# Linear attention in one kernel of six stages: features in row-tile pairs, key sums in column tiles, and the next sequence's key projections placed among the query features

### Which function is being tuned?

```python
def _elu1(x):
    return jnp.where(x > 0, x + 1.0, jnp.exp(x))
...
qkv = x @ w_qkv
q, k, v = jnp.split(qkv, 3, axis=-1)
q, k, v = (to_heads(q), to_heads(k), to_heads(v))
q_proj = _elu1(jnp.einsum('bhnd,hdf->bhnf', q, proj_matrix))
k_proj = _elu1(jnp.einsum('bhnd,hdf->bhnf', k, proj_matrix))
kv = jnp.einsum('bhnf,bhnd->bhfd', k_proj, v)
attn = jnp.einsum('bhnf,bhfd->bhnd', q_proj, kv)
k_sum = k_proj.sum(axis=2)
z = 1.0 / (jnp.einsum('bhnf,bhf->bhn', q_proj, k_sum) + 1e-08)
attn = attn * z[..., None]
out = attn.transpose(0, 2, 1, 3).reshape(b, n, d)
return out @ w_out + b_out
```

### What does the change do?

A feature pair is two products of 64 rows each, in the upper and the lower half of TensorE's rows, into two banks; a key pair is one tile of 128 tokens, of 2 x 2 such products with 256 columns. The key sums are made per pair of heads instead of per four: two products of 34 columns of weights and 128 columns of features stand in two column tiles of one bank. The turned sums are four transposes instead of eight. The next sequence's transposes and its four key projections are placed after named pairs of query features; its query and value projections follow the attending units, two after each. VectorE's layer norm of the next sequence is cut into two parts and starts earlier. The diff, cut to its core:

```diff
-        GROUP = QUAD * FEAT
+        RT2 = 2
+        R64 = P // RT2
+        PAIR_V = 2 * V1
+        KV_ROWS = R64 + PAIR_V
...
-        xT = sb("xT", [P, KC, CHUNK])
+        xT = sb("xT", [P, HB, KC, CHUNK])
...
-        kvT = sb("kvT", [P, HEADS // QUAD, GROUP])
+        kvT = sb("kvT", [P, PAIRS // 2, 2 * FEAT])
...
-        K_UNITS = BT * KC
-        UNITS = K_UNITS + HB * PAIRS
+        K_PAIRS = BT
+        Q_PAIRS = HB * PAIRS // RT2
...
+        T_AFTER = {K_PAIRS: 0, K_PAIRS + 3: 1}
+        KEYS_AFTER = {K_PAIRS + 1: 0, K_PAIRS + 2: 1, K_PAIRS + 4: 2, K_PAIRS + 5: 3}
+        SUMS_AFTER = {K_PAIRS + 1: 0, K_PAIRS + 2: 1, K_PAIRS + 3: 2, K_PAIRS + 4: 3}
+        KV_AFTER = K_PAIRS + 6
+        KEYS = [("k", h, c) for h in range(HB) for c in range(KC)]
+        REST = [(what, h, c) for h in range(HB) for what in ("q", "v") for c in range(KC)]
...
             def feature(b, u):
-                if u < K_UNITS:
-                    into = k_feat[:, u // KC, (u % KC) * CHUNK:(u % KC + 1) * CHUNK]
+                p, r = divmod(u, RT2)
+                if p < K_PAIRS:
+                    into = k_feat[:, p, :].rearrange("p (c r f) -> p c r f", c=KC, r=RT2)[:, :, r, :]
+                    source = psF[:, u % FS, :].rearrange("p (c f) -> p c f", c=KC)
+                    power = exped[:, u % FS, :].rearrange("p (c f) -> p c f", c=KC)
                 else:
-                    h, pair = divmod(u - K_UNITS, PAIRS)
-                    into = q_feat[:, pair, h * CHUNK:(h + 1) * CHUNK]
+                    h, q = divmod(p - K_PAIRS, PAIRS // RT2)
+                    c, j = divmod(q, PAIRS // RT2 // KC)
+                    into = q_feat[:, c * (PAIRS // KC) + r * RT2 + j, h * CHUNK:(h + 1) * CHUNK]
+                    source, power = psF[:, u % FS, :], exped[:, u % FS, :]
                 dve.wait_ge(exp_ready, b * UNITS + (u + 1 + FS))
-                nc.vector.scalar_tensor_tensor(into, psF[:, u % FS, :], 0.0, exped[:, u % FS, :], ALU.max, ALU.add).then_inc(psF_free, 1)
+                nc.vector.scalar_tensor_tensor(into, source, 0.0, power, ALU.max, ALU.add).then_inc(psF_free, 1)
...
                 for u in range(UNITS):
-                    if u == K_UNITS // 2 and more:
+                    if more and u == 2:
                         norm.statistics(dve, b + 1, 0)
-                    if u == K_UNITS and more:
-                        layer_norm(b + 1)
+                    if more and u == RT2 * K_PAIRS - 4:
+                        dve.wait_ge(norm.rstd_ready, b + 2)
+                        layer_norm(b + 1, 0)
+                    if more and u == RT2 * K_PAIRS + 2:
+                        layer_norm(b + 1, 1)
...
             def body(b, more):
-                half_units = UNITS // 2
-                for u in range(UNITS):
-                    if on_act(u):
-                        act.wait_ge(feat_done, b * UNITS + (u + 1))
-                        act.wait_ge(exp_ready, b * UNITS + (u + 1))
-                        nc.scalar.activation(negative[:, u % FS, :], psF[:, u % FS, :], ACT.Relu, scale=-1.0).then_inc(neg_act, 1)
-                        act.wait_ge(neg_act, b * half_units + (u // 2 + 1))
-                    else:
-                        act.wait_ge(neg_dve, b * half_units + (u // 2 + 1))
-                    act.wait_ge(psF_free, b * F_USES + (u + 1))
-                    nc.scalar.activation(exped[:, u % FS, :], negative[:, u % FS, :], ACT.Exp, scale=-1.0 if on_act(u) else 1.0).then_inc(exp_ready, 1)
-                    if u == K_UNITS + 11:
-                        copy_kvT(b, 0)
-                copy_kvT(b, 1)
+                for p in range(FEAT_PAIRS):
+                    for r in range(RT2):
+                        exponential(b, RT2 * p + r)
+                    if more and p in T_AFTER:
+                        copy_xT(b + 1, T_AFTER[p])
+                    if more and p in KEYS_AFTER:
+                        i = KEYS_AFTER[p]
+                        copy_proj(b + 1, i, *KEYS[i], 1)
+                    if p == KV_AFTER - 1:
+                        copy_kvT(b)
...
+                    if more:
+                        for i in (2 * o, 2 * o + 1):
+                            copy_proj(b + 1, len(KEYS) + i, *REST[i], i % 2)
...
-            def sums(b, group, used):
-                if group % 2 == 0:
-                    pe.wait_ge(slot_free[group // 2], used + 1)
-                if group == 0:
-                    pe.wait_ge(psF_free, b * F_USES + (K_UNITS + FS))
-                for t in range(BT):
-                    last = nc.tensor.matmul(psQ[0:QUAD * V1, group // 2, (group % 2) * GROUP:(group % 2 + 1) * GROUP],
-                                            v_one[:, t, group * QUAD:(group + 1) * QUAD, :].rearrange("p h v -> p (h v)"),
-                                            k_feat[:, t, group * GROUP:(group + 1) * GROUP], start=t == 0, stop=t == BT - 1)
-                if group % 2 == 1:
-                    last.then_inc(kvT_done, 1)
...
+            def features(b, p):
+                rows = [slice(r * R64, (r + 1) * R64) for r in range(RT2)]
+                slots = [(RT2 * p + r) % FS for r in range(RT2)]
+                pe.wait_ge(psF_free, b * F_USES + (RT2 * p + RT2))
+                if p < K_PAIRS:
+                    half = HEADS * FEAT // KC // RT2
+                    for c in range(KC):
+                        for r in range(RT2):
+                            last = nc.tensor.matmul(psF[:, slots[r], c * half:(c + 1) * half], kT[rows[r], c, p * P:(p + 1) * P],
+                                                    proj_diag[rows[r], c, r * half:(r + 1) * half], start=True, stop=True, skip_group_check=True)
+                            if c == KC - 1:
+                                last.then_inc(feat_done, 1)
+                else:
+                    h, q = divmod(p - K_PAIRS, PAIRS // RT2)
+                    c, j = divmod(q, PAIRS // RT2 // KC)
+                    for r in range(RT2):
+                        cols = slice((r * RT2 + j) * P, (r * RT2 + j + 1) * P)
+                        nc.tensor.matmul(psF[:, slots[r], :], proj_diag[rows[r], c, cols], qT[rows[r], c, h * CHUNK:(h + 1) * CHUNK],
+                                         start=True, stop=True, skip_group_check=True).then_inc(feat_done, 1)
+            def sums(b, k, used):
+                if k == 0:
+                    pe.wait_ge(slot_free[0], used + 1)
+                    pe.wait_ge(psF_free, b * F_USES + (RT2 * K_PAIRS + FS))
+                for t in range(BT):
+                    for m in range(2):
+                        pair = 2 * k + m
+                        last = nc.tensor.matmul(psQ[m * R64:m * R64 + PAIR_V, 0, k * P:(k + 1) * P],
+                                                v_one[:, t, 2 * pair:2 * pair + 2, :].rearrange("p h v -> p (h v)"),
+                                                k_feat[:, t, pair * P:(pair + 1) * P], start=t == 0, stop=t == BT - 1, skip_group_check=True)
+                if k == SUMS - 1:
+                    last.then_inc(sums_done, 1)
...
-                for u in range(UNITS):
-                    pe.wait_ge(psF_free, b * F_USES + (u + 1))
-                    if u < K_UNITS:
-                        t, c = divmod(u, KC)
-                        nc.tensor.matmul(psF[:, u % FS, :], kT[:, c, t * P:(t + 1) * P], proj_diag[:, c, :], start=True, stop=True).then_inc(feat_done, 1)
-                    else:
-                        h, pair = divmod(u - K_UNITS, PAIRS)
-                        c, m = divmod(pair, PAIRS // KC)
-                        nc.tensor.matmul(psF[:, u % FS, :], proj_diag[:, c, m * P:(m + 1) * P], qT[:, c, h * CHUNK:(h + 1) * CHUNK], start=True, stop=True).then_inc(feat_done, 1)
-                    if u >= K_UNITS + 4 and (u - K_UNITS) % 3 == 0:
-                        sums(b, (u - K_UNITS) // 3 - 2, used)
...
+                for p in range(FEAT_PAIRS):
+                    features(b, p)
+                    if more and p in T_AFTER:
+                        transposes(b + 1, T_AFTER[p], turned)
+                        turned = turned + 1
+                    if p in SUMS_AFTER:
+                        sums(b, SUMS_AFTER[p], used[0])
+                    if more and p in KEYS_AFTER:
+                        project(b + 1, *KEYS[KEYS_AFTER[p]], 1, used[1])
+                        used[1] = used[1] + 1
+                    if p == KV_AFTER:
+                        turn_sums(b, turned)
+                used[0] = used[0] + 1
                 pe.wait_ge(kv_ready, b * 8 + 8)
                 for o in range(O_UNITS):
-                    h, c = divmod(o, KC)
-                    pe.wait_ge(psF_free, b * F_USES + (UNITS + 2 * o + 2 if o else UNITS + FS))
-                    for part, left in ((1, k_sum), (0, kv)):
-                        for q in range(4):
-                            last = nc.tensor.matmul(psF[q * 32:(q + 1) * 32, (UNITS + 2 * o + part) % FS, :], left[:, c * 4 + q, :],
```

(158 more changed lines are left out.)

22 lines of the change are left out of this document (7 added, 15 removed).

### What does the profiler show before the change?

The page is one execution under the profiler, slowest core; times in us unless marked ns, Lnnn a source line. Parts: engine busy times, 40 slices in busy tenths (PEclk is TensorE's granted clock), DMA queues, the critical chain, the costliest instruction groups (busy, mean ns, idle before and its releaser), DMA issues. The chain is left out here.

```text
span 3587.9 us, 109837 instructions
## 1 busy us (share of the span) xinstructions
PE 3200.2 (89%) x44034; PEld 1943.1 (54%) x44036; DVE 2503.4 (70%) x5307; ACT 2074.2 (58%) x3153; POOL 1105.7 (31%) x1378
## 2 busy tenths in 40 slices
PE   3695899999999999999999999999944978789978
PEld 1574555555655555655555655555523756444446
DVE  6412787888788788688878787878845128465567
ACT  2121487887588788578878767878821211344421
POOL 1522333333333333333333333333313335100015
PEclk7698999999999999999999999999976989899989
DMA  4333000000000000000000000000032340000001
GB/s 150 89 76 71 1 3 3 1 1 4 15 3 1 3 1 2 16 3 2 1 3 1 4 3 4 1 1 3 3 104 68 83 87 22 1 1 0 0 1 47
DMA packets 74529, 79.38 MB, mean 22 GB/s; under 512 B 14608, under 2 KB 69312, under 8 KB 74304
## 3 DMA queue, kind: packets, MB, share of 16 engines
q1 hardware_dynamic: 62080, 60.08, 5.4%
q0 software_dynamic: 12288, 17.05, 2.9%
HBM read 51.68 MB, written 29.62 MB: 23 GB/s over the span
## 5 line engine op out<-in xcount | busy, mean ns | idle before, releaser
L1055 PE MATMUL at_logits<-at_k_hi,at_q_hi 128*128 128x512 f16 x2048 | 781.5, 382 | 28.9 <-issue 15.9
L933 ACT ACTIVATE at_p_full<-at_logits,at_nmax,at_iscale 128x1024 f32<-128x1024 f32 x512 | 617.8, 1207 | 301.2 <-DVE at_nmax L669 296.1
L1055 PE MATMUL at_logits<-at_k_lo,at_q_hi 128*128 128x512 f16 x2048 | 776.9, 379 | 0.0
L1055 PE MATMUL at_logits<-at_k_hi,at_q_lo 128*128 128x512 f16 x2048 | 776.7, 379 | 0.0
L874 POOL TENSOR_TENSOR at_q_lo<-at_q_full,at_q_hi 128x256 f16<-128x256 f32 x512 | 344.4, 673 | 1160.0 <-DVE at_q_hi L658 1155.7
L682 DVE SCALAR_TENSOR_TENSOR at_p_lo<-at_p_full,at_rsum,at_p_hi 128x1024 f16<-128x1024 f32 x512 | 657.0, 1283 | 8.5 <-ACT at_p_hi L939 6.8
L939 ACT ACTIVATE at_p_hi<-at_p_full,at_rsum 128x1024 f16<-128x1024 f32 x512 | 597.7, 1167 | 11.8 <-DVE at_rsum L677 11.8
L943 ACT COPY at_a<-at_mixed 128x512 f32 (+1 forms) x1024 | 544.5, 586 | 13.6 <-PE at_mixed L1071 13.6
L664 DVE TENSOR_REDUCE at_top<-at_logits 128x1 f32<-128x512 f32 x512 | 353.2, 690 | 210.3 <-PE at_logits L1055 176.0
L1067 PEld LDWEIGHTS at_mixed<-at_wp_hi,at_p_hi 64*128 64x128 f16 x8192 | 357.6, 95 | 235.5 <-ACT at_a L943 184.7
L1067 PE MATMUL at_mixed<-at_wp_hi,at_p_hi 64*128 64x64 f16 x8192 | 418.0, 191 | 14.9 <-ACT at_a L943 11.6
(11 more groups left out here) (269 smaller groups left out, 4419.8 us busy)
## 6 DMA issues: line engine op xcount, KB each, us to landing
moe_x_wdown<-in_W_down SPq DMA_DIRECT2D x16, 640.0 KB
rows_scratch<-moe_r_rows SPq DMA_DIRECT2D x2, 4224.0 KB, 15.0
moe_x_wup<-in_W_up SPq DMA_DIRECT2D x8, 682.0 KB, 5.1
moe_r_x<-in_x SPq DMA_DIRECT2D x8, 512.0 KB, 9.5
at_x<-x_scratch SPq DMA_DIRECT2D x4, 1024.0 KB, 5.4
x_scratch<-at_x SPq DMA_DIRECT2D x32, 128.0 KB, 1.7
moe_r_x<-x_scratch SPq DMA_DIRECT2D x8, 512.0 KB, 9.0
last_x_residual<-x_scratch SPq DMA_DIRECT2D x8, 512.0 KB, 8.9
```

The costliest lines, as they stand in the source:

```text
L933: nc.scalar.activation(p_full[:, slot % 2, :], psL[:, slot % 2, :], ACT.Exp, bias=nmax[:, slot:slot + 1], scale=iscale[:, 0:1], accum_out= ...
L1055: last = nc.tensor.matmul(psL[:, slot % 2, keys], left[:, slot, c, :], right[:, c, keys], start=k == 0, stop=k == 5)
```

### What were the times without the change?

| | before |
|---|---|
| time, median of 3 (us) | 3587.18 |
| lowest and highest (us) | 3587.16, 3590.49 |
| the profiled execution's own time (us) | 3589.68 |
| span of the profiled execution (us) | 3587.9 |
| busy: TensorE, VectorE, ScalarE, GpSimd (us) | 3200.2, 2503.4, 2074.2, 1105.7 |
| mean granted TensorE clock, share of full speed | 0.949 |
| first and last product of the linear attention begin at (us) | 3074.2, 3463.8 |
| its first feature product of the sequences 1, 2 and 4 begins at (us) | 3104.1, 3199.1, 3390.1 |

### What was expected?

TensorE was taken to bound the linear attention, except the key features, where VectorE sets the pace. Saving 18 us in three sequences, about 13 in the last and 1 at the start gave 68 us: 3,520 us predicted, range 3,497 to 3,553.

### What happened to the run time?

| | before | after |
|---|---|---|
| time, median of 4 (us) | 3587.47 | 3550.01 |
| lowest and highest (us) | 3587.16, 3590.49 | 3546.59, 3552.36 |
| the profiled execution's own time (us) | 3589.68 | 3552.36 |
| span of the profiled execution (us) | 3587.9 | 3550.6 |
| mean granted TensorE clock | 0.949 | 0.94 |

What follows compares the result with a forecast made beforehand.

Steps and rivals of the forecast that it cites:

- the sum: Linear attention: a sequence takes 77 us instead of 95, 18 saved three times, last about 13, first projections 1: 68 us.
- tiles overlap: Feature products and sums: if row tiles overlap as column tiles do, 32 features fall 28 to 14 us, sums 14.5 to about 7.
- no overlap at all: Row and column tiles: without any overlap, at full clock, the kernel would still take about 3,560 us.
- VectorE sets the key features: Key features: VectorE sets the pace, 33 us of feature operations a sequence plus 6 of normalisation; they stay near 22 us.
- TensorE's work in the query features: Query features: 22 us of TensorE against 18 of VectorE, with key projections (7 us) and transposes (2 us) moved in.
- the pause before the first attending unit would nearly go: Between query features and attending: the pause before the first attend nearly goes; no separate size given.
- the way to slower: Tiles do not overlap, query features start at lower clock: 37 us there become 56, kernel about 3,630 us; slower 0.04.
- 29 of attending and output projection: Attending: 4 x (1.7 + 3.4) us of TensorE against 4 x 4.4 of VectorE, plus output projection's 7: 29 with waits.
- the 26: Query features: taken as 26 us, above TensorE's 22, because only two pairs are in flight.
- its 13 us: Last sequence, which projects nothing: saves about 13 us.

### Why was the prediction right in direction and half wrong in size?

**The main cause.** The kernel is 37 us faster, ratio 0.9893 (0.9876 to 0.9910), because TensorE needs less time where TensorE is the bound, in the query features and the attending of the linear attention. Three parts of the change were undone, each by itself with the others in place. The key sums' products running in turn in two column tiles: without the overlap the kernel took 3574.5 us in place of 3550.0. The row tiles of the query features: with all feature products over 128 rows it took 3561.9; with those of the keys alone 3549.3, so the gain lies in the queries. The move of transposes and key projections: undone, it took 3564.6. The three losses (24.5, 11.9 and 14.5 us) come to more than 37, as each kernel also moves the lower clock and TensorE's idle time to other places. The earlier layer norm and the smaller turned sums were not undone alone.

**Near the edge.** Forecast were 3,520 us with a range of 3,497 to 3,553, and 3,550.0 were measured: 30 us from the forecast and 3 us inside the slow end. The width of the range made up for terms of the sum that were too small.

**Right: tiles overlap.** The prediction argued from attending products in four column tiles (four in 1.03 us) that row tiles and two column tiles would overlap as well. A query pair took 1.06 us from start to start in place of 1.72, a group of sums 1.87 in place of 3.20 with the tiles one after the other. Its price for no overlap at all, 3,560 us at full clock, was too low: without the overlap of the sums alone the kernel took 3574.5.

**Right: VectorE sets the key features.** Forecast near 22 us, measured 22.0 in sequence 2, with TensorE busy for 12.1. Row tiles in the key features brought nothing (3549.3 us without them there). But the key features did not stay near 22: before, they took 19.3 us in sequence 2, with 16.6 of VectorE where it is now 18.8. That the layer norm placed there makes the difference was not tested.

**Too small: TensorE's work in the query features.** 22 us were forecast; from the first pair to the last product it was 27.1. The products themselves need 22.8, near what was summed: eight pairs of 0.86, four groups of sums and four projections of 1.72 each, two groups of transposes of 0.87, and 0.4 for the turned sums. What the sum left out is the border between tile shapes: pairs take 0.20 more, groups of sums 0.15, projections 0.19, transposes 0.15, in all 3.3 us a sequence, 10 us for the three; 0.8 is a wait for the copy of the sums. With all feature products over 128 rows, a projection between two feature pairs took 1.72 us, beside row tiles 1.91; that the neighbours' shape makes the difference is shown. The Trainium skill, TensorEngine Tiling (Array Packing), section Tiling Modes, says that changing the tiling mode (not just the tile) drains TensorE; the trace agrees in that a border costs time, about 0.1 us on each side.

**Wrong: the pause before the first attending unit would nearly go.** It grew. In sequence 2 of the kernel before, TensorE waited for 1.27 us between the turned sums and the first attending product:

```profile
3253.93 1.94 PE L1496 MATMUL lin_psF<-lin_q_feat,lin_k_sum 128*32 128x512 f32 x8 [1.27 <-ACT lin_k_sum L1397]
```

Now it is 3.60 us between the last feature pair's end and the first attending product of each of the first three sequences (3.38 in the last). Before, the last group of sums (3.62 us busy, from 3247.58) stood behind the last query features and covered what ScalarE and VectorE still did to them. Now a feature pair comes last (3236.79), and the first attending unit waits for all features and for the copies of the turned sums. The turned sums are ready early, but their eight small copies stand behind the last exponentials in ScalarE's program order, and ScalarE hardly idles there. Its timeline in sequence 2:

```profile
3235.00 1.18 ACT L1406 COPY lin_kvT<-lin_psQ 34x512 f32<-34x512 f32 x2
3236.42 0.60 ACT L1427 ACTIVATE lin_negative<-lin_psF 128x512 f32<-128x512 f32 x1 [0.23 <-ACT lin_kvT L1406]
3237.12 1.15 ACT L1432 ACTIVATE lin_exped<-lin_negative 128x512 f32<-128x512 f32 x2
3238.18 0.58 ACT L1427 ACTIVATE lin_negative<-lin_psF 128x512 f32<-128x512 f32 x1
3238.87 0.63 ACT L1432 ACTIVATE lin_exped<-lin_negative 128x512 f32<-128x512 f32 x1
3239.78 0.63 ACT L1432 ACTIVATE lin_exped<-lin_negative 128x512 f32<-128x512 f32 x1 [0.29 <-DVE lin_negative L1292]
3240.32 0.19 ACT L1417 COPY lin_kv<-lin_psT 64x64 f32<-64x64 f32 x1
...
3241.18 0.22 ACT L1418 COPY lin_k_sum<-lin_psT 64x64 f32<-64x64 f32 x1
```

From the copy of the sums (3235.00) to the last of the small copies there is no gap over 0.3 us. The copies end at 3241.40. VectorE's last feature ends at 3241.14, hardly earlier:

```profile
3240.45 0.69 DVE L1306 SCALAR_TENSOR_TENSOR lin_q_feat<-lin_psF,lin_exped 128x512 f32<-128x512 f32 x1 [0.18 <-ACT lin_exped L1432]
```

So by these rows, moving the copies alone would shorten the pause by some 0.3 us, an estimate; the rest is the way of the last pair through ScalarE and VectorE. No run took this pause away; what it costs beyond its length is the clock.

**Left out of the sum: the lower granted clock.** The prediction kept it for the way to slower. In the trace it is there in part: in the key features TensorE, now done in less time, waits for VectorE, and its granted clock is 0.82, 0.77 and 0.67 in the first three sequences, against 0.92, 1.00 and 0.92 in the kernel before. In sequences 1 and 3 the query features then begin with products at the lower of the two levels (1.2 in place of 2.4 GHz: a pair in 2.01 us) and take 33.3 and 33.4 us, in sequence 2 they do not and take 30.7; after the 3.6 us pause the first attending products run at the lower level as well. With products that nothing uses in the pause alone the attending ran at full clock (29.0 us in place of 31.5), the query features of all three sequences began at the lower one, and the time stayed at 3551.0. With such products behind the key pairs too, the kernel took 3539.5 us. So the clock costs about 10 us. The Trainium skill, TensorE: Matmul & The Clock Gate, Part 1, has the throttled clock as the default that activity releases; the runs agree, 0.92 without and 1.00 with the added products in the attending.

**The sum again.** Forecast 18 us less for each of three sequences, 13 for the last, 1 at the start; measured 9.4, 11.8, 8.6, 6.6 and 0.9. By stage, the forecast for a sequence was 22 us of key features, 26 of query features with the pause, and 29 of attending and output projection. The three sequences took 25 us more than that. The lower clock has 11 of them (the query features of sequences 1 and 3 against the 30.7 us of sequence 2, and the attending against its 29.0 at full clock), which fits the 10.5 us that the added products gave back. The query features at 30.7 in place of 26 us have 14: 5.1 us more TensorE time and 3.6 of pause, less the 4 us that the 26 held above TensorE's 22. In the last sequence the query features fell from 31.2 to 22.8 us, but the key features grew by 1.2, and the attending, where TensorE waits for VectorE's reciprocals, went from 34.8 to 35.4; for its 13 us the prediction gave no terms.

### What carries over to other kernels?

Tiles of TensorE's rows or columns pay where TensorE is the bound (12 us for the rows and 24 for the columns here) and nothing on balance where another engine sets the pace; there they thin out TensorE's work, and here the granted clock fell with it, for that stage (0.67 to 0.82) and the start of the next. Count the borders between tile shapes, about 0.2 us each; a second query pair in a row added 0.86 us where a pair between other shapes took 1.06, but no run measured what another grouping would gain. Work moved from one TensorE-bound stage into another is worth mainly the idle time it fills: look for the stage in which TensorE waits. Before a product is put last in front of a wait, look at what the other engines still have to do to it: here the pause grew from 1.3 to 3.6 us.

### What did the runs show of the hardware?

- A product that nothing used, set behind each key pair and into the pause, made the kernel 10.5 us faster (3550.0 to 3539.5 us): the granted clock rose to 1.00 in the two stages that TensorE bounds, in each of the first three sequences.
- Filling only one of two thin stretches gained nothing (3551.0 us): the lower clock then fell on the query features of all three sequences. Without filling it already differed between sequences with the same work (query features of 33.3, 30.7 and 33.4 us). What decides where it falls stays open.
- Its weight loads (34 columns each, 32 records) do not set the price of a group of sums: 1.87 us with products in turn on two column tiles, 3.20 with the same products one tile after the other.
- A product's time depends on the tile shape of its neighbours: a projection took 1.72 us between products of its own shape, 1.82 with one neighbour of another shape and 1.91 with two.
